# Gathered tiles turned by DMA transposes in an unrolled loop over expert tiles

### What is the reference?

```python
x = x + jnp.tanh(g_xattn[0]) * _L0_xattn_ref(_layernorm(x), fside_BxS2xS2_0, ctx_1024)
# _L0_ffn_ref on xt = _layernorm(x), N = 2048 tokens, E = 8, C = 512, F = 256:
top_vals, top_idx = jax.lax.top_k(xt @ w_router, 2)
probs = jax.nn.softmax(top_vals, axis=1)
w = jnp.zeros((N, E)).at[jnp.arange(N)[:, None], top_idx].add(probs)
h = jax.nn.silu(jnp.einsum('nc,ecf->enf', xt, w1)) * jnp.einsum('nc,ecf->enf', xt, w3)
y = jnp.einsum('enc,ne->nc', jnp.einsum('enf,efc->enc', h, w2), w)
out = x + jnp.tanh(g_ffn[0]) * y
```

### What was edited?

SyncE, which is otherwise done after the first stage, issues for every tile one transposing DMA from the gathered rows `xg` (128 x 1024 float16) to `xT` (eight blocks of 128x128), of which there are now three. TensorE's transposes of these rows and VectorE's copies of them are gone; VectorE still copies the token weights. The loop over tiles is written out in full on all engines. Each tile has an index column of its own in SBUF, used by its gather and its scatter (before, GpSimd copied it once for each). Scatters count on two semaphores, by the parity of the tile. A scatter waits for the tile before it only where the table `t_land` says so: at the first tile of an expert and in tiles behind the last expert; else for the tile three before it. ScalarE waits for the scatter two tiles back itself, where GpSimd released its buffer before. VectorE computes `t_land` in four more steps.

```diff
+TURNED = 3
+    f[:, C_LAND:C_LAND + TCOLS] = (np.arange(TCOLS)[None, :] - 1) // 2
-        xT = [carve([2 * CD, P], f16) for _ in range(2)]
+        xT = [carve([2 * CD, P], f16) for _ in range(TURNED)]
-        idx_g, idx_s = carve([AHEAD], u32), carve([2], u32)
+        idx, landed_cell = carve([TCOLS], u32), carve([TCOLS])
         def tiles(eng, body):
-            body(0, 0)
-            with eng.Fori(0, (TILES - 3) // AHEAD) as turn:
-                for k in range(1, AHEAD + 1):
-                    body(turn * AHEAD + k, k % AHEAD)
-            body(TILES - 2, (TILES - 2) % AHEAD)
-            body(TILES - 1, (TILES - 1) % AHEAD)
+            for g in range(TILES):
+                body(g, g % AHEAD)
...
# SyncE, after its last store
+            for g in range(TILES):
+                sp.wait_ge(gathered[g % AHEAD], 16 * (g // AHEAD) + 16)
+                if g >= TURNED:
+                    sp.wait_ge(gu_ready, g - TURNED + 1)
+                sp.dma_start_transpose(xT[g % TURNED], xg[g % AHEAD][:, 0:D].bitcast(f16)).then_inc(xT_in[g % TURNED], 16)
...
# VectorE
+            step(nc.vector.scalar_tensor_tensor(since, tiles1, 1.0, fst, ALU.subtract, ALU.subtract))
+            step(nc.vector.scalar_tensor_tensor(since, cnt, float(E), since, ALU.is_lt, ALU.mult))
+            step(nc.vector.scalar_tensor_tensor(land, since, 0.0, consts[:, C_LAND:C_LAND + TCOLS], ALU.is_equal, ALU.add))
+            step(nc.vector.tensor_scalar(t_land, land, 16.0, None, ALU.mult))
-            def x_to_sbuf(g, q):
-                s = q % 2
+            def weights_of(g, q):
                 col = dve.value_load(nth(t_wcol[0:1, :], g), min_val=D, max_val=D + E)
-                dve.wait_ge(xT_ps, g + 1)
-                nc.vector.tensor_copy(xT[s].rearrange("p a b -> p (a b)").bitcast(i32),
-                                      bank[s][:, :].bitcast(i32)).then_inc(xT_sb, 1)
-
+                dve.wait_ge(gathered[q], 16 * (g // AHEAD) + 16)
                 nc.vector.tensor_copy(nth(wcols, g), xg[q].bitcast(f32)[:, bass.ds(col, 1)]).then_inc(wcol_done, 1)
...
# ScalarE, before it writes yo[s]
-                if not isinstance(g, int) or g >= 1:
-
-                    act.wait_ge(yo_free, g)
+                if g >= 2:
+                    act.wait_ge(scattered[s], 16 * (g // 2))
...
# GpSimd
+            def gather(g):
+
                 col = pool.value_load(nth(t_list[0:1, :], g), min_val=0, max_val=E * LT - 1)
-                return slots[:, bass.ds(col, 1)]
-
-            def gather(g, q_):
-                nc.gpsimd.tensor_copy(idx_g[:, q_:q_ + 1], list_column(g)).then_inc(idx_g_done, 1)
-                pool.wait_ge(idx_g_done, g + 1)
-                passed(1)
-                pool.indirect_dma_start(xg[q_], None, rows, bass.IndirectOffsetOnAxis(idx_g[:, q_:q_ + 1], 0)
-                                        ).then_inc(gathered[q_], 16)
+                nc.gpsimd.tensor_copy(nth(idx, g), slots[:, bass.ds(col, 1)]).then_inc(idx_done, 1)
+                if g >= AHEAD:
+                    pool.wait_ge(xT_in[(g - AHEAD) % TURNED], 16 * ((g - AHEAD) // TURNED) + 16)
+                    pool.wait_ge(wcol_done, g - AHEAD + 1)
+                pool.wait_ge(idx_done, g + 1)
+                pool.indirect_dma_start(xg[g % AHEAD], None, rows, bass.IndirectOffsetOnAxis(nth(idx, g), 0)
+                                        ).then_inc(gathered[g % AHEAD], 16)
+
+            def scatter(g):
+
+                s = g % 2
+                if 1 <= g <= 2:
+                    pool.wait_ge(scattered[1 - s], 16)
+                if g >= 3:
+
+                    landed = pool.value_load(nth(t_land[0:1, :], g), min_val=16, max_val=8 * (TILES + 1))
+                    pool.wait_ge(scattered[1 - s], landed)
+                    one = consts[:, C_E:C_E + 1]
+                    nc.gpsimd.tensor_tensor(nth(landed_cell, g), one, one, ALU.mult)
+                pool.wait_ge(y_sb, g + 1 + 2)
+                pool.indirect_dma_start(out_rows, bass.IndirectOffsetOnAxis(nth(idx, g), 0), yo[s], None,
+                                        compute_op=ALU.add).then_inc(scattered[s], 16)
 
             def tile(g, q_):
-                s = q_ % 2
                 if exists(g + AHEAD):
-
-                    pool.wait_ge(xT_ps, g + 1)
-                    pool.wait_ge(wcol_done, g + 1)
-                    passed(0)
-                    gather(g + AHEAD, q_)
-                nc.gpsimd.tensor_copy(idx_s[:, s:s + 1], list_column(g)).then_inc(idx_s_done, 1)
-                pool.wait_ge(idx_s_done, g + 1)
-                pool.wait_ge(y_sb, g + 1 + 2)
-                if isinstance(g, int) and g == 0:
-                    passed(2)
-                else:
-
-                    pool.wait_ge(scattered, g * 16)
-                    passed(2).then_inc(yo_free, 1)
-                pool.indirect_dma_start(out_rows, bass.IndirectOffsetOnAxis(idx_s[:, s:s + 1], 0), yo[s], None,
-                                        compute_op=ALU.add).then_inc(scattered, 16)
+                    gather(g + AHEAD)
+                scatter(g)
...
# TensorE
-            def turn_x(g, q):
-                ps = bank[q % 2][:, :].bitcast(f16)
-                pe.wait_ge(gathered[q], (g - q) * (16 // AHEAD) + 16)
-                for j in range(2 * CD):
-                    ins = nc.tensor.transpose(ps[:, j * P:(j + 1) * P], xg[q][:, 0:D].bitcast(f16)[:, j * P:(j + 1) * P], ident16)
-                ins.then_inc(xT_ps, 1)
-
-                pe.wait_ge(xT_sb, g + 1)
+                pe.wait_ge(xT_in[g % TURNED], 16 * (g // TURNED) + 16)
...
-                if exists(g + 2):
-                    turn_x(g + 2, (q + 2) % AHEAD)
-                down(g, s)
-
-            turn_x(0, 0)
-            turn_x(1, 1)
-            gate_up(0, 0)
+                down(g, s, expert.pop(g))
+
+            gate_up(0, 0, expert[0])
```

More of the change, by code:

```diff
@@ L43 @@
 C_MAG = C_G1 + TCOLS
-C_NMAG, C_HALF, C_NHALF, C_E, C_IE, C_END = (C_MAG + n for n in (1, 2, 6, 10, 14, 14 + E))
+C_NMAG, C_HALF, C_NHALF, C_E, C_IE, C_LAND, C_END = (C_MAG + n for n in (1, 2, 6, 10, 14, 14 + E, 14 + E + TCOLS))
 H_ID, H_TRI, H_ONE, H_PRE, H_SUM, H_IOTA, H_TOK, H_IT, H_END = 0, 128, 256, 384, 416, 424, 552, 680, 696
@@ L184, in build @@
         ended, ended_te = carve([TCOLS, E]), carve([TCOLS, E])
-        cnt, fst, tmp_t = carve([TCOLS]), carve([TCOLS]), carve([TCOLS])
+        cnt, fst, tmp_t, since = carve([TCOLS]), carve([TCOLS]), carve([TCOLS]), carve([TCOLS])
+        land, t_land = carve([TCOLS]), carve([TCOLS], i32)
         ident = consts[:, C_ID:C_ID + P]
@@ L239, in build @@
         r_tables, r_slots = sem("r_tables"), sem("r_slots")
-        yo_free = sem("yo_free")
-        idx_g_done, idx_s_done = sem("idx_g_done"), sem("idx_s_done")
+        idx_done = sem("idx_done")
         gathered = [sem(f"gathered{q_}") for q_ in range(AHEAD)]
-        xT_ps, xT_sb, wcol_done = sem("xT_ps"), sem("xT_sb"), sem("wcol_done")
+        xT_in, wcol_done = [sem(f"xT_in{k}") for k in range(TURNED)], sem("wcol_done")
         gu_ready, sil_ready, hf_ready = sem("gu_ready"), sem("sil_ready"), sem("hf_ready")
         hhi_ready, hlo_ready, hT_ps, hT_sb = sem("hhi_ready"), sem("hlo_ready"), sem("hT_ps"), sem("hT_sb")
-        y_ps, y_sb, scattered = sem("y_ps"), sem("y_sb"), sem("scattered")
+        y_ps, y_sb, scattered = sem("y_ps"), sem("y_sb"), [sem(f"scattered{s}") for s in range(2)]
         def full(eng, b, use):
@@ L292, in tiles @@
         def tiles(eng, body):
-            body(0, 0)
-            with eng.Fori(0, (TILES - 3) // AHEAD) as turn:
-                for k in range(1, AHEAD + 1):
-                    body(turn * AHEAD + k, k % AHEAD)
-            body(TILES - 2, (TILES - 2) % AHEAD)
-            body(TILES - 1, (TILES - 1) % AHEAD)
+            for g in range(TILES):
+                body(g, g % AHEAD)
         def exists(g):
-            return not isinstance(g, int) or g < TILES
+            return g < TILES
         def nth(v, g):
@@ L696, in _ @@
             nc.vector.memset(cells[:, 24:25], 0.0).then_inc(y_sb, 2)
-            nc.vector.memset(cells[:, 25:26], 0.0).then_inc(yo_free, 1)
             nc.vector.memset(cells[:, 26:27], 0.0).then_inc(rows_st, 1)
@@ L769, in tile @@
                 if exists(g + 2):
-                    x_to_sbuf(g + 2, (q + 2) % AHEAD)
+                    weights_of(g + 2, (q + 2) % AHEAD)
                 if exists(g + 1):
                     h_tile(g + 1, (q + 1) % 2)
-            x_to_sbuf(0, 0)
-            x_to_sbuf(1, 1)
+            weights_of(0, 0)
+            weights_of(1, 1)
             h_tile(0, 0)
@@ L1034, in _ @@
             pool.wait_ge(x1_st, 16 * B)
-            def list_column(g):
+            def gather(g):
                 col = pool.value_load(nth(t_list[0:1, :], g), min_val=0, max_val=E * LT - 1)
-                return slots[:, bass.ds(col, 1)]
-            def gather(g, q_):
```

(43 more changed lines are left out.)

### What did one profiled run look like?

The page is one execution under the profiler, slowest core; times in us unless marked ns, Lnnn a source line. Parts: engine busy times, 40 slices in busy tenths (PEclk is TensorE's granted clock), DMA queues, the critical chain, the costliest instruction groups (busy, mean ns, idle before and its releaser), DMA issues.

```text
span 509.2 us, 8390 instructions
## 1 busy us (share of the span) xinstructions
PE 345.3 (68%) x2178; PEld 216.8 (43%) x2179; DVE 316.7 (62%) x762; ACT 209.2 (41%) x348; POOL 311.4 (61%) x428
## 2 busy tenths in 40 slices
PE   0628667665877388324541799998999989898920
PEld 0516444654456356212441555554444445444410
DVE  2685999999999999887959244433333433334310
ACT  1657667653866297506350033332222222232210
POOL 0483357936596558674746537676676767676651
PEclk9958879676886689557555999999999999999985
DMA  7535614640274015520511325556555565656542
GB/s 239 191 97 192 218 42 164 210 167 0 74 263 161 1 41 173 202 89 37 206 49 37 94 56 92 119 86 104 102 100 109 91 117 88 107 98 102 107 68 36
DMA packets 33314, 57.67 MB, mean 113 GB/s; under 512 B 2896, under 2 KB 13392, under 8 KB 33296
## 3 DMA queue, kind: packets, MB, share of 16 engines
q0 software_dynamic: 8896, 21.31, 23.4%
q1 hardware_dynamic: 24400, 36.14, 21.0%
HBM read 38.71 MB, written 18.74 MB: 113 GB/s over the span
## 4 chain that ended last, share of the span: by engine, by line
issue 22%; POOL 15%; DVE 14%; POOLq 8%; PE 3%; DMA 3%; ACT 0%; DVEq 0%; ACTq 0%
POOL gate_cell L930 7%; POOLq L1037 7%; DVE arena L519 3%; DMA out<-arena 2%; POOL arena L1055 1%; DVE arena L641 1%; POOL arena L1044 1%; POOL out L1064 1%; DVE arena L434 1%; DVE arena L531 1%; DVE small L391 1%; DVE small L441 1%; POOL arena L1041 1%; DVE small L396 1%; DVE arena L506 1%
## 5 line engine op out<-in xcount | busy, mean ns | idle before, releaser
L1093 PE MATMUL bank<-consts,arena 128*128 128x128 f32 x384 | 76.1, 357 | 50.8 <-ACT arena L818 14.6
L930 POOL TENSOR_TENSOR gate_cell<-consts 128x1 f32<-128x1 f32 x127 | 48.0, 378 | 68.3 <-DMA out<-arena 51.1
L1093 PEld LDWEIGHTS bank<-consts,arena 128*128 128x128 f32 x384 | 60.4, 183 | 65.3 <-issue 41.2
L1064 POOL DMA_INDIRECT out<-arena x39 | 63.2, 1619 | 7.8 <-issue 3.7
L1213 PE MATMUL bank<-w,arena 128*128 x156 | 59.4, 381 | 12.4 <-issue 12.4
L1214 PE MATMUL bank<-w,arena 128*128 x156 | 59.1, 379 | 0.0
L764 DVE COPY arena<-bank 128x256 int32<-128x256 int32 x39 | 16.6, 425 | 66.7 <-PE bank L1242 65.1
L750 DVE COPY arena<-bank 128x512 int32<-128x512 int32 x39 | 27.0, 692 | 40.2 <-PE bank L1207 40.2
L916 ACT ACTIVATE arena<-bank,arena 128x512 f32<-128x512 f32 x39 | 26.7, 685 | 54.5 <-POOL gate_cell L930 54.5
L1044 POOL DMA_INDIRECT arena<-rows,arena x41 | 42.3, 1033 | 6.1 <-issue 0.4
L903 ACT ACTIVATE arena<-bank 128x256 f32<-128x256 f32 x39 | 15.0, 384 | 72.0 <-PE bank L1219 72.0
(11 more groups left out here) (139 smaller groups left out, 772.4 us busy)
## 6 DMA issues: line engine op xcount, KB each, us to landing
arena<-in_L_ffn_w SPq DMA_DIRECT2D x24, 512.0 KB, 3.6
arena<-in_x SPq DMA_DIRECT2D x8, 1024.0 KB, 6.4
rows<-arena SPq DMA_DIRECT2D x4, 1056.0 KB, 4.2
arena<-in_fside_BxS2xS SPq DMA_DIRECT2D x4, 1024.0 KB, 5.6
out<-arena SPq DMA_DIRECT2D x4, 1024.0 KB, 6.0
arena<-in_ctx SPq DMA_DIRECT2D x4, 512.0 KB, 3.5
arena<-rows,arena POOLq DMA_INDIRECT x41, 3.8
out<-arena POOLq DMA_INDIRECT x39, 4.8
```

What stands on the lines that cost most here:

```text
L930: return nc.gpsimd.tensor_tensor(gate_cell[:, c:c + 1], one, one, ALU.mult)
L1064: pool.indirect_dma_start(out_rows, bass.IndirectOffsetOnAxis(idx_s[:, s:s + 1], 0), yo[s], None, compute_op=ALU.add).then_inc(scattered, 16)
L1093: ins = nc.tensor.transpose(ps[:, i * P:(i + 1) * P], src[:, i, c * P:(c + 1) * P], ident)
```

### What were the times without the change?

| What | Value |
|---|---|
| time, median of 3 runs | 512.17 us |
| span of the profiled execution | 509.2 us |
| busy: TensorE / VectorE / ScalarE / GpSimd | 345.3 / 316.7 / 209.2 / 311.4 us |
| instructions | 8,390 |
| 400 to 420 us, in the tile loop: TensorE / VectorE / ScalarE / GpSimd busy | 18.36 / 7.67 / 5.42 / 13.69 us |
| same stretch: granted TensorE clock, DMA share | 1.00, 0.59 |
| median from issue to landing, gathers / scatters | 3.8 / 4.8 us |

### What was predicted before the run?

The prediction saw serial scatters and TensorE at nearly one pace, then TensorE bounding the loop at about 4.5 us a tile. 512 - 29 (loop) - 6 (end) + 4 (start) = 481, plus 5 for contention and unrolled code: 486 us, range 468 to 540.

### Faster or slower?

The edit cost 0.73% of the run time.

The changed kernel takes 516.24 us (median of 20 runs, 513.24 to 524.31) against 512.39 us for the kernel before (20 runs, 510.54 to 514.56). The ratio is 1.0073 with a 95% interval of 1.0049 to 1.0096: slower by 0.7%, where 5% faster was forecast. The profiled execution has a span of 515.3 us, 6.1 us above the one before: the first scatter comes 4.1 us later, the 39 scatters take 0.5 us less from first to last, and the end behind the last scatter is 2.4 us longer.

What follows compares the result with a forecast made beforehand.

Steps and rivals of the forecast that it cites:

- the lead: Loop: each transposing DMA has two tiles of lead, about 9 us, in which to land.
- the size of the load: DMA engines in the loop: a 0.26 MB tile's transpose adds 0.8 us to 3.1, giving 3.9 us, below 4.5.
- contention and written-out code: Whole kernel: 5 us added to the sum of 481 us for contention and unrolled code.
- way to a slower kernel: DMA engines: small packets, turning at 3 us or more, over 6 us a tile, late gathers, about 545 us; slower overall 0.33.
- the price set for the start: Before the first tile: one more transfer and four more table steps cost about 4 us.
- what the gain was owed to: Loop: TensorE needs about 4.8 us a tile, without its 0.61 us of transposes about 4.5 us, which bounds the loop.
- one term of 29 us: Loop over 39 tiles: removed transposes and relaxed scatter waits together save 0.74 us a tile, 29 us.
- The chain of scatters: Loop before the change: serial scatters take 5.24 us a tile; relaxed waits with two result buffers allow about 3.2 us.
- The tail: End: of 12 us from TensorE's last product to the last scatter's issue, 6 us should go.

### Why was the prediction wrong?

The forecast was 486 us; measured were 516.2 us. The change is two changes of opposite sign, and the one in its name has the wrong one.

**The main cause.** The transposing DMAs cost 5.4% (1.0073 / 0.9554), about 26 us, and the rest of the change gains 4.5%, about 22 us. With TensorE's transposes and VectorE's copies put back and all else kept, the kernel took 490.1 us, where the kernel before took 511.9 us beside it. Of the 26 us, 12 to 19 are sheer load on the DMA engines: with TensorE turning and the same 39 DMA transposes going into a spare buffer that no product reads, the kernel took 502.2 us, a ratio to the kernel before of 0.9918, against 490.1 us and 0.9554 without them. The ratios give 19 us, the times as measured 12; the two kernels were run at different times, beside which the kernel before took 505.6 and 511.9 us. The remaining 8 to 14 us come with the place of the transposes between gather and product: with six gather buffers in place of four, which leaves the load and lengthens the lead, the changed kernel took 504.3 us, 12 us less.

**Step that failed first: the size of the load.** The prediction put a tile's transpose at 0.8 us of all sixteen engines, from the plain queue's 0.34 MB/us, and added 5 us for contention and written-out code together. The load alone cost 12 to 19 us. The transposes took 1.83 us a tile: about 28 ns for each of 1,024 packets of 256 bytes. Together with 3.1 us of gathers and scatters this is 4.9 us of engine time a tile, in a loop meant to run at 4.5 us. The prediction's way to a slower kernel told of this case in the right words, small packets and late gathers, but priced it at 545 us, for a transpose of 3 us or more and over 6 us of engine time a tile. With 4.9 us the engines did not bound every tile alike: many scatters still followed each other in 4.3 us, and the loop's average of 5.27 us (184.3 us over 35 intervals) came with the waits below. Nor is the DMA share a bound by itself: from 380 to 400 us it came to 1.13, so the packets' times overlap in the count.

The Trainium skill, "Advanced Engine Details and Errata", section "X-Bar Transpose (TRN2)", says that transposing DMAs are as fast as regular ones. This trace does not agree: 0.144 against 0.34 MB/us, both by the time that the queue's packets took.

**Where the load bites.** Not evenly, but at the tiles that wait for a landing. At the first tile of an expert GpSimd holds its scatter until the one before has landed, and its next gathers stand behind that scatter in its order. Without the DMA transposes one such scatter landed in 4.9 us and the interval was 5.2 us. With them as mere load the same one landed in 7.6 us and the interval was 8.0 us. Within experts the intervals were 4.3 us without the load and mostly 4.0 to 4.7 us with it. The changed kernel adds waits of TensorE: its two longest gaps, 10.7 us at 410 us and 10.2 us at 465 us, are mostly GpSimd waiting for a late result (6.9 and 4.9 us), and the first is not at a boundary at all.

**Step that failed second: the lead.** The prediction said that a transpose has two tiles, about 9 us, to land in. It can start only when its gather has landed, and gather and transpose one after the other took 4.6 and 5.1 us at the median, up to 8.6 and 8.8 us. Before the gap of 10.7 us they took 4.8 and 8.7 us, 13.6 us from the gather's issue to the product. TensorE waited 32.3 us for turned tiles, 6.7 us of it at the first, and after the longer waits it ran at a lower clock for a while (below). With six gather buffers in place of four this wait fell to 12.2 us and the time to 504.3 us: worth about 3%, but not the whole, as the load stays. The first scatter came at 303.8 us, against 299.7 us before, so the price set for the start (4 us) was about right.

**Step that failed third: what the gain was owed to.** The prediction took TensorE for the bound after the change, at 4.8 us a tile with transposes and 4.5 us without, by the busy time of 18.36 in 20 us. But products are recorded at 0.38 us each and start 0.21 us apart, so busy time counts their tails and hides part of each pause. In the kernel with TensorE turning, a tile ran without pause in 4.55 us with all eight transposes in it, and GpSimd, which the prediction gave 3.9 us, needed 4.3 us from scatter to scatter even without a landing to wait for. So taking the transposes off TensorE could free at most 0.25 us a tile, 10 us in all, before GpSimd bounds the loop. The gain forecast is there, but it is the scatters' freedom: when every scatter was made to wait for the one before again, with TensorE turning, the kernel was 1.4% slower than the kernel before, in place of 4.5% faster. The prediction had put TensorE's transposes and the relaxed waits into one term of 29 us.

**What held.** The chain of scatters at 5.24 us a tile did bound the kernel before, and relaxing it gave short intervals; 490.1 us without the DMA transposes is near the 486 us forecast for the whole. How near is partly luck: that kernel keeps the 0.61 us of transposes a tile that the forecast took off. The tail held too: 6 of the 12 us from TensorE's last product to the last scatter were to go, and 5.8 us are left in the changed kernel, although the tiles behind the last expert still wait for each other (5.0 and 5.2 us apart at 493.6, 498.6 and 503.7 us).

### What carries over to other kernels?

Before moving work from an engine to the DMA queues, price its packets and not only its bytes (those of 256 bytes took 28 ns each here, those of 1.5 KB on average 70 ns), add them to what the queues already carry in that loop, and ask which semaphore waits for a landing: those waits stretch first, and what stands behind them in the same engine's order stretches with them. Check also what the freed engine's next rival needs; here GpSimd at 4.3 us stood right behind TensorE's 4.55 us, so there was little to win. When one diff holds two ideas, price them apart: the one named last in it (a scatter waits only where rows can collide) was worth 5 to 6%, the one named first cost 5%.

### What did the runs show of the hardware?

A transposing DMA of 128 x 1024 float16 from SBUF to SBUF is moved in packets of 256 bytes, 28 ns each with a few of 4 bytes counted in. One of half the size takes less than half of the engines' time (0.87 against 1.83 us) but lands at the same median (5.2 against 5.1 us, both in loaded loops).

TensorE's granted clock also took part. Windows of the changed kernel (busy time and instructions of each engine, granted clock, DMA share, GB/s):

```profile
400.00:420.00 20.00, 14.81 (x64) 6.36 (x62) 4.07 (x12) 4.01 (x10) 9.31 (x13) 0.83 1.10 152
420.00:440.00 20.00, 17.57 (x92) 8.16 (x93) 5.74 (x17) 6.28 (x13) 12.83 (x17) 1.00 0.85 139
```

and of the kernel with TensorE's transposes back:

```profile
400.00:420.00 20.00, 20.00 (x129) 10.44 (x128) 8.19 (x22) 6.57 (x14) 13.33 (x18) 1.00 0.70 119
```

Where the changed kernel's TensorE had stood idle for 4.86 us, the granted clock averages 0.83 over the stretch (part of it at 1.2 in place of 2.4 GHz), and the product after the pause took 0.61 us in place of 0.38. From its first gate product to its first down product this tile took 5.5 us (412.61 to 418.13), where the one at 394.95 took 2.9 us. Not every wait does this. In the loop the clock fell after the waits of 4.86 and 3.58 us, and within 0.7 us after two of 2.5 and 2.7 us; after others of 2.6 and 2.8 us the products stayed at 0.38 us. The four slowed tiles took 4.5, 4.5, 5.5 and 5.5 us in place of 2.8, by these rows about 9 us of TensorE's time; how much of it reached the kernel's time was not measured. The kernels with TensorE turning and with six gather buffers kept 1.00 from 300 to 460 us, so this cost goes with the short lead.
